# Two attention layers with routed feed-forwards: constants, small loads and the expert product put at other places

### What is the reference?

```python
# block 1: attention of 8 "heads", each 16 rows of a batch, on the 256 columns
qh = layernorm(x).reshape(16 * 8, 16, 256); kh = vh = ctx.reshape(16 * 8, 16, 256)
qk = einsum('bdm,bdn->bmn', qh, kh) / 4
x = x + einsum('bmn,bcn->bcm', softmax(qk), vh).reshape(16, 128, 256)
# block 2: expert choice; every one of 16 experts takes its 128 best of the 2048 rows
xf = layernorm(x).reshape(2048, 256)
S = softmax(xf @ router_w + router_b)              # 2048 x 16
G, idx = top_k(S.T, 128)
x = x + zeros.at[idx].add(G[..., None] * (xf[idx] @ expert_w + expert_b))
# block 3: masked attention on ctx; block 4: the better half of each batch's rows
# through a feed-forward with gelu (256 -> 1024 -> 256)
```

### Which lines change?

- SyncE: the input of the third pair is loaded after the parts of the second are written; the small loads are split into the router's (issued at batch 1), the mask (batch 3) and the rest (batch 5).
- VectorE: index constants and search constants move from the start and from the end of attention into batch step 5, mask bias and valid into step 7; the third pair's statistics stand after the first batch's maxima. The ones in values are written half by VectorE early, half by GpSimd.
- The last batch's normalised rows are made by VectorE instead of GpSimd.
- `yw` has no bias row any more (GpSimd adds the bias to the copied y), uses four banks, and the products of batches 0 to 8 and half of that of batch 9 stand in attention's tail; the other 13 half products stand one behind each of the first 13 totals.

```diff
@@ SyncE
             write_k_parts(0)
             write_q_parts(0)
             load_stacks(0)
-            load_in(2)
             write_k_parts(1)
             write_q_parts(1)
-            sp.dma_start(mask_u8[:, :, :], mask...to_broadcast([P, NB, P])).then_inc(s["mask_loaded"], 16)
+            load_in(2)
             load_stacks(1)
...
-                if b == 0:
-                    load_small()
                 if not second and u + 2 < NU:
                     load_stacks(u + 2)
                 if second and u + 4 < NU:
                     load_in(u + 4)
+                if b == 1:
+                    load_router()
+                if b == 3:
+                    sp.dma_start(mask_u8[:, :, :], mask...to_broadcast([P, NB, P])).then_inc(s["mask_loaded"], 16)
+                if b == 5:
+                    load_small()
@@ GpSimd
             pool.wait_ge(s["ones_done"], 1)
+            pool.memset(values[:, NB // 2:NB, :, :, C:2 * C].rearrange("p b k h c -> p (b k h) c"), 1.0).then_inc(s["values_ones"], 1)
...
-            for p in range(NB + 2):
+            for p in range(NB + 1):
...
+            i = (NB - 1) % 2
+            inverse_root(rstd[:, i:i + 1], mv[:, i, 1:2], var_eps[:, i:i + 1], 1.0, "stats1", "var1", "root1", NB - 1)
+            pool.wait_ge(s["w_small"], 16 * 6)
+            for t in range(NU):
+                wait_apart(pool, s["yw_done"], t + 1)
+                pool.tensor_tensor(y[:, 2 * t:2 * t + 2, :], y[:, 2 * t:2 * t + 2, :],
+                                   eb_rows[:, 0:D].unsqueeze(1).to_broadcast([P, 2, D]), ALU.add).then_inc(s["yb_done"], 1)
@@ VectorE
             dve.wait_ge(s["ident_done"], 1)
+            dve.tensor_copy(ident_bf[:, :], ident[:, :])
+            dve.memset(values[:, 0:NB // 2, :, :, C:2 * C].rearrange("p b k h c -> p (b k h) c"), 1.0).then_inc(s["values_ones"], 1)
...
             split_first(1)
-            stats_q(2)
-            (13 operations: earlier, ident_bf, free_lo, part_lo, ..., earlier_batch)
+            def constants(): (the same without ident_bf, then the memsets of thr, taken, trial, cand)
+            def masks(): (mask_bias, and valid, which stood behind the router's softmax)
...
-            dve.memset(values[:, :, :, :, C:2 * C].rearrange("p b k h c -> p (b k h) c"), 1.0)
             for b in range(2):
                 for h in range(NH):
                     maximum(b, h)
                 negate(b)
+                if b == 0:
+                    stats_q(2)
             for p in range(NB + 3):
...
-                if p == 1:
-                    (mask_bias)
+                if p == 5:
+                    constants()
+                if p == 7:
+                    masks()
...
+                if p - 2 == NB - 1:
+                    i = (NB - 1) % 2
+                    dve.wait_ge(s["root1"], NB)
+                    dve.tensor_scalar(xn[:, i, :], xs[:, NB - 1, :], mv[:, i, 0:1], rstd[:, i:i + 1],
+                                      ALU.subtract, ALU.mult).then_inc(s["xn_ready"], 1)
@@ ScalarE: y copied from four banks; pairs 0 to 2 of it in attention's tail
@@ TensorE
-            def yw(b): (4 passes of the product and a product of a row of ones with the bias)
+            def yw_half(b, k):
+                ...
+                ins = pe.matmul(yw_bank[(b // 2) % 4][:, (b % 2) * D:(b % 2 + 1) * D], xnt_all[:, b, k, :], wr_moving[:, k, 0:D],
+                                start=(k == 0), stop=(k == 1))
...
+            turn_back(NB - 2)
             yw(0)
             yw(1)
+            values_of_four(NB - 1, 1)
+            router(NB - 3)
+            yw(2)
+            turn_values(NB - 1)
+            yw(3)
+            xn_t(NB - 2)
+            yw(4)
+            turn_back(NB - 1)
+            router(NB - 2)
+            yw(5)
+            yw(6)
+            yw(7)
+            xn_t(NB - 1)
+            yw_half(8, 0)
+            router(NB - 1)
+            yw_half(8, 1)
+            yw_half(9, 0)
...
             for n in range(DIGITS):
                 total(n)
-                if n + 2 < NB:
-                    yw(n + 2)
+                if n < 13:
+                    yw_half((n + 19) // 2, (n + 19) % 2)
```

More of the change, by code:

```diff
@@ L176, in build_program @@
         c_bank, d_bank = score_bank, scoret_bank
+        yw_bank = score_bank + scoret_bank
         hid_bank, y_bank, put_bank = [pv_bank, turned_bank], t0_bank, [t1_bank, t0_bank]
         pick_t_psum = t1_bank[:, 0:P // 2].bitcast(BF16)
-        names = """passed kept w_ones parts_written stacks_loaded w_small w_big mask_loaded
+        names = """passed kept w_ones w_router values_ones yb_done parts_written stacks_loaded w_small w_big mask_loaded
         iota_done ident_done consts_done ones_done k_high k_rest k_mid k_split q_ready q_high q_rest q_mid q_split stats_q var_q root_q bn_q
@@ L246, in load_neg_rows, with load_row, load_router @@
                                  neg_rows[NH * part:NH * (part + 1), b % 2, :]).then_inc(neg_loaded[b % 2], 16)
+            def load_row(dst, row, semaphore):
+                sp.dma_start(dst, row.rearrange("(a n) -> a n", a=1).to_broadcast([P, row.shape[0]])).then_inc(semaphore, 16)
+            def load_router():
+                for half in range(2):
+                    sp.dma_start(wr_moving[:, half, D:D + NE], router_w[half * P:(half + 1) * P, :]).then_inc(s["w_router"], 16)
+                load_row(eb_rows[:, D:D + NE], router_b, s["w_router"])
             def load_small():
@@ L250, in load_small @@
                     sp.dma_start(wr_moving[:, half, 0:D], expert_w[half * P:(half + 1) * P, :]).then_inc(s["w_small"], 16)
[L251 to L254, removed]
+                load_row(eb_rows[:, 0:D], expert_b, s["w_small"])
+                load_row(wr_rows[:, :], w_r, s["w_small"])
+                load_row(b2_rows[:, :], b2, s["w_small"])
                 sp.dma_start(br_rows[:, :], b_r.to_broadcast([P, 1])).then_inc(s["w_small"], 16)
@@ L266, in _ @@
             load_stacks(0)
-            load_in(2)
             write_k_parts(1)
             write_q_parts(1)
-            sp.dma_start(mask_u8[:, :, :], mask.rearrange("(a b) m -> a b m", a=1).to_broadcast([P, NB, P])).then_inc(s["mask_loaded"], 16)
+            load_in(2)
             load_stacks(1)
@@ L286, in _ @@
                     load_in(u + 4)
+                if b == 1:
+                    load_router()
+                if b == 3:
+                    sp.dma_start(mask_u8[:, :, :], mask.rearrange("(a b) m -> a b m", a=1).to_broadcast([P, NB, P])).then_inc(s["mask_loaded"], 16)
+                if b == 5:
+                    load_small()
             sp.wait_ge(s["scorest_ready"], STEPS * NU)
@@ L475, in _, with constants @@
-            n_consts = k[0]
+            def constants():
+                link(dve.tensor_scalar(earlier[:, :], free_f[:, :], part_f[:, 0:1], None, ALU.is_lt))
+                link(dve.tensor_scalar(work_i[:, :], free_i[:, :], 15, None, ALU.bitwise_and))
+                link(dve.tensor_scalar(work_p[:, 0:1], part_i[:, :], 15, None, ALU.bitwise_and))
+                link(dve.tensor_scalar(work_p[:, 1:2], part_i[:, :], 4, None, ALU.logical_shift_right))
+                dve.tensor_copy(free_lo[:, :], work_i[:, :])
+                dve.tensor_copy(part_lo[:, :], work_p[:, 0:1])
+                link(dve.tensor_copy(part_hi[:, :], work_p[:, 1:2]))
+                link(dve.tensor_scalar(work_i[:, :], free_i[:, :], 4, None, ALU.logical_shift_right))
+                link(dve.tensor_copy(free_hi[:, :], work_i[:, :]))
+                dve.tensor_scalar(batch_of[:, :], free_f[:, 0:NH], part_hi[:, 0:1], None, ALU.is_equal)
+                link(dve.tensor_scalar(same_expert[:, :], free_lo[:, :], part_lo[:, 0:1], None, ALU.is_equal))
+                link(dve.scalar_tensor_tensor(earlier_batch[:, :], free_hi[:, :], part_hi[:, 0:1], same_expert[:, :],
+                                              ALU.is_gt, ALU.mult))
+                dve.memset(thr[:, :], 0)
+                dve.memset(taken[:, :], 0)
+                dve.memset(trial[:, 0, :], 4 ** DIGITS)
+                for n in range(3):
+                    dve.memset(cand[:, n:n + 1], (n + 1) * 4 ** (DIGITS - 1))
+                    ins = dve.memset(trial[:, 1, n:n + 1], (n + 1) * 4 ** (DIGITS - 1))
+                ins.then_inc(s["cand_ready"], 1)
@@ L477, in maximum, with masks @@
+            def masks():
+                dve.wait_ge(s["mask_loaded"], 16)
+                dve.tensor_scalar(mask_bias[:, :, :], mask_u8[0:1, :, :], -1.0, -MASKED, ALU.add, ALU.mult)
+                dve.tensor_reduce(valid[:, :], mask_u8[:, :, :], AX.X, ALU.max)
             def maximum(b, h):
@@ L515, in take_logits @@
                 if b == 0:
-                    dve.wait_ge(s["w_small"], 16 * 9)
+                    dve.wait_ge(s["w_router"], 16 * 3)
                 dve.wait_ge(s["lg_ready"], b + 1)
```

(63 more changed lines are left out.)

### What does the profiler show before the change?

The page is one execution under the profiler, slowest core; times in us unless marked ns, Lnnn a source line. Parts: engine busy times, 40 slices in busy tenths (PEclk is TensorE's granted clock), DMA queues, the critical chain, the costliest instruction groups (busy, mean ns, idle before and its releaser), DMA issues.

```text
span 400.3 us, 6984 instructions
## 1 busy us (share of the span) xinstructions
PE 310.3 (78%) x2064; PEld 208.3 (52%) x2064; DVE 263.3 (66%) x894; ACT 169.0 (42%) x389; POOL 115.7 (29%) x202
## 2 busy tenths in 40 slices
PE   1012894688988888989967799982589999999995
PEld 0000252355555555655544355541369898888884
DVE  4418866494978787887234666666577888878531
ACT  4201264374766767766830011010124456744631
POOL 1005253073747474231231000001124342243200
PEclk9999999596899999999995555555558999999999
DMA  3698539683848582900060000000000000000001
GB/s 112 152 197 176 120 104 158 164 156 109 158 133 152 141 159 83 158 3 3 3 210 0 0 2 0 0 0 1 0 0 3 2 26 26 26 26 1 26 28 52
DMA packets 19742, 28.74 MB, mean 72 GB/s; under 512 B 3538, under 2 KB 17794, under 8 KB 18178
## 3 DMA queue, kind: packets, MB, share of 16 engines
q1 hardware_dynamic: 19714, 28.40, 31.5%
HBM read 19.82 MB, written 8.39 MB: 70 GB/s over the span
## 4 chain that ended last, share of the span: by engine, by line
PE 37%; POOL 15%; DVE 15%; issue 14%; DMA 9%; SPq 4%; ACT 3%; POOLq 1%; DVEq 1%; ACTq 0%
PE scoret_bank L1003 8%; PE scoret_bank L1004 5%; POOL rstd L331 4%; POOL xn L349 4%; PE score_bank L912 4%; DMA q_stack<-q_parts_dram 3%; DMA xs<-in_x_dram 3%; PE pv_bank L938 3%; PE scoret_bank L924 3%; PE rows_bank L1161 3%; DMA q_parts_dram<-q_parts 2%; POOL var_eps L329 2%; DVE row_max L480 2%; PE score_bank L1142 2%; PE turned_bank L1079 2%
## 5 line engine op out<-in xcount | busy, mean ns | idle before, releaser
L480 DVE TENSOR_REDUCE row_max<-score_bank 128x2 f32<-128x512 f32 x128 | 83.4, 686 | 29.3 <-PE score_bank L912 27.5
L761 ACT ACTIVATE probs<-scoret_bank 128x512 f32<-128x512 f32 x128 | 72.9, 597 | 43.8 <-PE scoret_bank L924 42.3
L912 PE MATMUL score_bank<-k_stack,q_stack 96*128 96x256 bf16 x256 | 56.7, 310 | 42.1 <-DMA q_stack<-q_parts_dram 30.0
L912 PEld LDWEIGHTS score_bank<-k_stack,q_stack 96*128 96x128 bf16 x256 | 22.0, 108 | 66.4 <-DMA q_stack<-q_parts_dram 30.9
L924 PE MATMUL scoret_bank<-q_stack,k_stack 98*128 98x256 bf16 x256 | 52.4, 291 | 1.2 <-ACT probs L761 0.8
L329 POOL TENSOR_SCALAR var_eps<-mv 128x1 f32<-128x1 f32 x48 | 9.1, 190 | 134.3 <-DVE mv L628 91.6
L938 PE MATMUL pv_bank<-probs,values 128*32 128x256 f32 x512 | 37.2, 412 | 0.0
L1003 PE MATMUL scoret_bank<-wr_moving,xnt_all 128*128 128x256 f32 x64 | 32.9, 669 | 0.0
L924 PEld LDWEIGHTS scoret_bank<-q_stack,k_stack 98*128 98x128 bf16 x256 | 25.4, 105 | 9.9 <-ACT probs L761 4.3
L1161 PE MATMUL rows_bank<-k_stack,probs 128*128 128x256 f32 x128 | 29.4, 382 | 0.0
L331 POOL TENSOR_TENSOR rstd<-var_eps,minus_half 128x1 f32<-128x1 f32 x48 | 26.6, 553 | 8.8 <-POOL var_eps L329 8.8
(11 more groups left out here) (185 smaller groups left out, 587.2 us busy)
## 6 DMA issues: line engine op xcount, KB each, us to landing
k_parts_dram<-k_parts SPq DMA_DIRECT2D x24, 128.0 KB
q_parts_dram<-q_parts SPq DMA_DIRECT2D x24, 128.0 KB
k_stack<-k_parts_dram SPq DMA_DIRECT2D x8, 384.0 KB, 4.9
q_stack<-q_parts_dram SPq DMA_DIRECT2D x8, 384.0 KB, 6.7
ctx<-in_ctx_dram SPq DMA_DIRECT2D x8, 256.0 KB, 3.8
xs<-in_x_dram SPq DMA_DIRECT2D x8, 256.0 KB, 4.4
k_stack<-k_parts_dram SPq DMA_DIRECT2D x8, 256.0 KB, 7.4
q_stack<-q_parts_dram SPq DMA_DIRECT2D x8, 256.0 KB, 8.5
```

The lines of the kernel that those rows point to most:

```text
L480: dve.tensor_reduce(row_max[:, b % 2, :, h], score_bank[step % 2][:, :].rearrange("p (m n) -> p m n", m=2), AX.X, ALU.max).then_inc(s["max ...
L761: act.activation(probs[:, t % 8, :], scoret_bank[t % 2][:, :], ACT.Exp).then_inc(s["exp_done"], 1)
L912: ins = pe.matmul(score_bank[step % 2][:, m * D:(m + 1) * D], q_stack[0:QROWS, slot, h, i, m * P:(m + 1) * P], k_stack[0:QROWS, slot, h, i ...
```

### What were the times without the change?

| | before |
|---|---|
| time, median of 3 (range) | 401.83 us (401.2 to 404.6) |
| profiled execution: its time / its span | 402.07 / 400.3 us |
| busy PE / DVE / ACT / POOL | 310.3 / 263.3 / 169.0 / 115.7 us |
| 36 to 60 us: PE busy, granted clock, DMA share | 21.1 us, 1.00, 0.57 |
| 60 to 77 us | 8.5 us, 0.75, 0.93 |
| 77 to 203 us (rest of attention's loop) | 111.5 us, 0.95, 0.49 |
| 203 to 214 us (its tail) | 4.8 us, 0.75, 0.50 |
| 222 to 270 us (digits) | 44.9 us, 0.50, 0.00 |
| 280 to 300 us | 14.5 us, 0.50, 0.00 |
| 300 to 400 us | 93.3 us, 0.98, 0.07 |

### Did it help?

New time over old: 0.969, so faster.

The changed kernel takes 390.11 us (median of 4 runs, 388.22 to 395.19) where the kernel before took 401.51 us beside it (400.83 to 404.6): ratio 0.969, 95% interval 0.963 to 0.975; the run of 395.19 us was disturbed and is left out of the ratio (without it the median is 389.52). The profiled executions have spans of 387.6 and 400.3 us, 12.7 us apart.

The account below looks back on a forecast made before the run. It took VectorE to bound the start, and TensorE, filled by a whole expert product, the digits. From 401.8 us: less 14 at the start, plus 5.5 in mid-attention, less 14 for digits and tail, gives 379 us, range 368 to 390.

Parts of the forecast that it names:

- The digit of 2.29 us: Threshold search: half a product fits under 2.29 us; thirteen digits at 0.89 less and 1.0 after the last compare, 12.5 us.
- The tail: Attention's end to the turning: 3.3 us of wait and 0.9 for moved normalised rows go, added products cost about 2.5.
- The start: Early attention: maxima about 8 us earlier, third pair's stacks in at about 59 us instead of 73.4, gaining 14 us.
- The price in mid-attention: Constants (3.7 us), mask bias and valid (2.3 each) in VectorE's mid-attention stream give back about 5.5 us.
- strongest way to a slower time: Low clock in the tail delays the last router 10 us, GpSimd's ones 3, constants and masks cost 8: 406 us.

### Why the direction and half of the gain came as predicted, and the other half did not

**The main cause of the 12.7 us by which the span of the profiled execution fell is the search for the thresholds.** The search has 15 rounds, called digits. Before, a whole expert product with its bias row stood on TensorE behind the total of each digit's counts, at the low clock (granted 0.50), and a digit took 3.18 us, though VectorE needs 2.2 to 2.4. With half a product per digit and no bias row, first to last total takes 35.7 us instead of 44.5: 8.8 us. Another 1.2 us of the gain lie ahead of the digits, where the router's probabilities no longer wait on TensorE for two expert products. The product's part of the change alone, put on the kernel before, gave a span of 390.7 us instead of 400.3, which is 9.6 of the 12.7 us (1.3 of the 9.6 in attention, whose loop this part hardly touches), and 0.981 of the time where the whole change gave 0.969. The prediction had this mechanism, at 12.5 us for the digits.

It said 379 us, a gain of 22.8; the time is 390.1, at the upper end of its range of 368 to 390, and the gain is half the forecast. Three terms of its sum fell short. By the traces, attention gained 2.6 us where 14 less 5.5, that is 8.5, were forecast; the digits 8.8 where 12.5 were; the way from attention to the digits 1.2 where 1.7 were. The terms one by one:

**The digit of 2.29 us.** The prediction took it from the first digit before and priced 13 digits at it, 12.5 us with the last total. The step that failed is that nothing would lengthen this digit again; it put what GpSimd's new additions of the bias do to VectorE at nothing. Four of them, 1.26 us each, fall into the digits, and each time a VectorE addition on two operands of SBUF (the memory on the chip that the engines work in), one element a partition, lasts 1.17 to 1.25 us instead of 0.15, until GpSimd ends. That digit becomes 3.14 to 3.30 us, and the 12.5 us become 8.8. With the additions left out every digit took 2.22 to 2.43 us, first to last total 31.8, which is 12.7 less than before, and the kernel took 385.0 us. The sign stood in the kernel before: at 64.87 us a VectorE operation on two tensors, 0.17 us otherwise, took 1.08 beside one of GpSimd. The Trainium skill, "SBUF — State Buffer", section "Who interferes with whom", says that VectorE and GpSimd share a pair of ports which one of them holds for its whole instruction, and that a VectorE instruction with two SBUF inputs contends with a GpSimd instruction that reads SBUF, while one with at most one such input, outside the two-port modes, does not. The trace agrees for GpSimd's additions: at 213.03 a reduction of one input ran wholly beside one of them at its usual 0.42 us, and the two-input operation of 222.03 was held to 223.21. It does not agree for GpSimd's normalisation of rows, which reads one tensor from SBUF: four times in the kernel before, a two-input operation of VectorE ran beside it in 0.17 or 0.18 us, unheld.

**The tail.** This is the way from the last exp of attention to the turning (transposition) of the router's probabilities. The forecast took 3.3 us away for the turning's wait and 0.9 for the last normalised rows, made by VectorE instead of GpSimd, and gave 2.5 back for the products placed there, net 1.7; measured 1.2. The 3.3 us came (the turning starts 0.1 us behind the softmax, before 3.35), but the move of the last normalised rows gave next to nothing: that operation met GpSimd and took 1.34 us, where GpSimd's own had taken 1.22, and from GpSimd's root, the operation ahead of it, to the transposition behind it 0.2 us were gained. Two operations of the softmax were held as well, 0.42 and 1.0 us. Without the additions of the bias the tail was 2.3 us shorter.

**The start.** Attention takes its scores' operands from "stacks" of a pair of batches, written to DRAM in parts and loaded back. The forecast had the third pair's stacks in at 59 us instead of 73.4, for 14 us; they landed at 64.0, and the next batch, the fifth, started 8.3 us earlier. The step that failed took the 7 us by which the maxima start earlier as a gain. They were, at 29.23 instead of 36.42, but the pair's parts are written only when they have been made, and that chain, over ScalarE and GpSimd, was no shorter: it began at 32.9 us, before 32.0, as the change itself loads the pair's input later (landed at 32.8, before 28.2), and the writes were issued from 45.2 us, before 45.9. What was gained came from the small loads no longer standing there, 4.8 us of issue and 4.6 us of transfer. In the changed kernel with the small loads put back there, 7.0 of the 8.3 us went, and 5.7 us of them were still missing at the end of attention.

**The price in mid-attention.** The prediction gave 5.5 us back for constants and masks in VectorE's stream; they took 3.4 and 3.1 us, by the lead over the kernel before, which was 9.6 us at the eighth batch, 6.2 at the ninth, 6.4 at the tenth, 3.3 at the eleventh, and 2.9 at the last maximum. That they would cost time here was right, at 6.5 instead of 5.5 us; one price was misread, as mask bias took 1.21 us in the kernel before and not 2.3. It did not have the small loads behind batch 5, which in SyncE's stream stand ahead of the writes of a pair's parts. Moving the constants away alone won nothing (ratio 0.972 against 0.969), since that second delay of about the same length came to light in the next step: 13.5 us instead of 9.8. With constants, masks and small loads all out of the middle, the masks being left out of the kernel, the ratio was 0.956. What the small loads did of this is not shown: with them moved the median fell by 4.4 us, but in the one trace the last maximum came only 0.5 us earlier. How much is the masks' alone is open too: their step shrank by 3 us in the trace, the median by 1.1. And part of the price buys something: with the product's part alone, where VectorE's reduction of the mask (2.27 us) still stood behind the softmax, it delayed the first digit by 1.5 us.

The forecast's strongest way to a slower time, 406 us, needed attention's tail at the low clock. It ran at the full one (granted 1.00 from 190 to 210 us, with TensorE busy 18.9 of 20 us): the clock fell at 208.4 in the kernel before and at 216.7 after. It also wanted 3 us of delay at the start from GpSimd's writing of ones; the first root there started 1.5 us later (7.7 us, before 6.2), and the writes of the second pair's parts 0.5 us (19.4, before 18.9).

### What carries over to other kernels?

Where a short chain on one engine sets a period, place what fills the other engines by what they share with it: an addition of 1.26 us on GpSimd held an operation of 0.15 us on VectorE for nearly all of it, and without the eight additions the kernel took 385.0 instead of 390.1 us. Look for such a meeting in the profile before the change: a row that takes several times its usual time beside one of the other engine. Before moving work out of one place on an in-order stream, look for the second wait that ends right behind the one removed; here early maxima, and later early constants, gained almost nothing for that reason. Ask of every small load what is issued behind it on the same queue: put ahead of the third pair's stacks, they cost 5.7 us at the end of attention.

### What did the runs show of the hardware that was not expected?

- How short the held operation is does not matter: 128 x 1 integers took 1.17 to 1.25 us beside a GpSimd addition, and 0.15 alone. What GpSimd does matters: in the kernel before, a VectorE operation on two tensors of 128 x 16 took 1.07 to 1.10 us beside its operations on two tensors, and 0.17 or 0.18 beside its normalisation of rows, on one tensor.
- GpSimd is held too. In the kernel after, its subtraction of 124.59 us, which starts 0.07 us behind VectorE's mask bias (124.52 to 125.72), took 2.15 us; the other five took 1.15 or 1.16, and with mask bias left out all six took 1.15 to 1.17.
- Behind the two stalls in mid-attention the clock was low: after 3.5 us in which TensorE was busy 0.85 or 1.24 us, the granted clock was 0.50 for 3.4 and 6.8 us. The Trainium skill, "TensorE: Matmul & The Clock Gate", "Part 1: The HAM clock gate", says that the clock follows how busy the engine has been; these rows agree. It also fell where TensorE had been busy more: 1.9 to 2.0 of 3.4 to 3.5 us in the kernel with the small loads at batch 13, and 1.97 of 3.4 in the kernel before, whose clock was 0.50 from 92.4 to 102.6 us. What the low clock cost in these stretches was not measured by itself.
- A bias row as a product of one row of ones (two passes, 1 x 128 by 1 x 256) took 1.15 us at the low clock in the chain of the kernel before, against 1.92 for the four passes of the real product, and the row and the next total were each preceded by 0.65 us of issue.
